# First and cross attention in one pipeline of 128 tiles, statistics of x made inside it by GpSimd, and a fused text product in the quantised part

### What does this kernel compute?

```python
x = x + _L0_attn_ref(_layernorm(x), Wq, Wk, Wv, rel_table, gamma, beta)      # 64 tiles "a0"
x = x + _L0_xattn_ref(_layernorm(x), ctx_768, wq, bq, wk, bk, wv, bv, wo, bo)  # 64 tiles "x0"
x = x + _L0_ffn_ref(_layernorm(x), ...)
x = x + _L1_attn_ref(_layernorm(x), ...)                                     # causal, 64 tiles "a1"
x = x + _L1_xattn_ref(_layernorm(x), ctx_768, ...)                           # quantised part
x = x + _L1_ffn_ref(_layernorm(x), ...)

# inside _L1_xattn_ref; W is made ternary, the input is rounded to 8 bits by one scale of the whole tensor
i_scale = max(max(abs(x)), 1e-8) / 127
qx = clip(round(x / i_scale), -128, 127)
out = (qx @ qW.T) * (w_scale * i_scale) + b
fused = bitnet_linear(text_embeddings, W_txt, b_txt)
for Wa, ba in ((W_att0, b_att0), (W_att1, b_att1)):
    kv = bitnet_linear(image_embeds, Wa, ba); k = concatenate([kv, kv])
    attn = softmax(fused @ k.T / sqrt(e))
    fused = fused + 0.1 * attn @ k
```

### What was edited?

The two attentions become one block with T = 128 tiles: `attention(..., ("a0", "x0"))`. Tiles 0 to 63 follow the first attention, tiles 64 to 127 the cross attention on the x that the first has updated. VectorE's `bn_stats` of x stays (now with a semaphore); GpSimd combines it in batches of eight tiles (`variance_x`), ScalarE takes the root, VectorE inverts it. One `mean_and_rstd` block goes. The causal attention also makes row maxima and minima of x on VectorE (two reductions for each quad), and its context product comes one step later. From these and mean and rstd `input_scale` gets the maximum of the normalised x. `turn_x`, `quantise` and `bit_linear` become one block, `text_product`. In the quantised attention the sums of the exponentials move from ScalarE's accumulator to a reduction on VectorE, and two updates become one.

```diff
--- before.py
+++ after.py
...
     def tile(s, lag):
-        return s - lag if 0 <= s - lag < NT else None
+        return s - lag if 0 <= s - lag < T else None
+
+    def first(s, lag):
+        return s - lag if 0 <= s - lag < NP else None
+
+    def second(s, lag):
+        return s - lag - NP if 0 <= s - lag - NP < NT else None
 
...
-                n, i = chunk(s, 2)
+                n, i = chunk(s, 3)
...
+                if paired:
                     b = batch(s, 12)
                     if b is not None:
                         root_o(b)
+                    b = batch(s, 28)
+                    if b is not None:
+                        root_x(b)
                     for half in range(2):
                         b = batch(s, 14 + half)
                         if b is not None:
                             normalise_o(2 * b + half)
...
+            def root_x(b):
+                r = slice(8 * b, 8 * b + 8)
+                act.wait_ge(s_lv, b + 1)
+                act.activation(rstd[:, r], var[:, r], ACT.Sqrt).then_inc(s_lr, 1)
...
+
+            def first_stats(t):
+                dve.wait_ge(s_xo, t // 4 + 1)
+                dve.bn_stats(st6[:, t, :], x[:, t, :]).then_inc(s_xs, 1)
+
+            def invert_x(b):
+                r = slice(8 * b, 8 * b + 8)
+                dve.wait_ge(s_lr, b + 1)
+                dve.reciprocal(rstd[:, r], rstd[:, r]).then_inc(s_ln, 1)
+
+            def extremes(g, kind):
+                v, at = x[:, 4 * g:4 * g + 4, :], slice(4 * g, 4 * g + 4)
+                dve.wait_ge(s_x, 4 * g + 4)
+                dve.tensor_reduce(out=sb["x_max" if kind == ALU.max else "x_min"][:, at], in_=v, axis=AX.X, op=kind)
...
+                        invert_x(b)
+                t = second(s, 5)
+                if t is not None:
+                    stats(t)
+                for lag, kind in ((9, ALU.max), (11, ALU.min)):
+                    g = quad(s, -lag)
+                    if causal and g is not None:
+                        extremes(g, kind)
                 t = tile(s, 0)
...
@@ -619,10 +666,27 @@
 
             def normalise_tile(t):
                 after(pool, s_turn, t // 4)
-                ins = pool.tensor_scalar(xn[:, t % 4, :], x[:, t, :], sb["mean"][:, t:t + 1], sb["rstd"][:, t:t + 1],
-                                         ALU.subtract, ALU.mult)
+                if t >= NP:
+                    pool.wait_ge(s_ln, (t - NP) // 8 + 1)
+                u = t % NT
+                ins = pool.tensor_scalar(xn[:, t % 4, :], x[:, u, :], mean[:, u:u + 1], rstd[:, u:u + 1], ALU.subtract, ALU.mult)
                 if t % 4 == 3:
...
+            def variance_x(b):
+                r = slice(8 * b, 8 * b + 8)
+                pool.wait_ge(s_xs, 8 * b + 8)
+                pool.tensor_tensor(mean[:, r], st6[:, r, 1], st6[:, r, 4], ALU.add)
+                pool.tensor_tensor(dif[:, r], st6[:, r, 1], st6[:, r, 4], ALU.subtract)
+                pool.tensor_tensor(var[:, r], st6[:, r, 2], st6[:, r, 5], ALU.add).then_inc(s_lm, 1)
+                pool.wait_ge(s_lm, b + 1)
+                pool.tensor_scalar(mean[:, r], mean[:, r], 0.5, None, ALU.mult)
+                pool.tensor_tensor(dif[:, r], dif[:, r], dif[:, r], ALU.mult)
+                pool.tensor_scalar(var[:, r], var[:, r], 1.0 / DIM, LN_EPS, ALU.mult, ALU.add).then_inc(s_lh, 1)
+                pool.wait_ge(s_lh, b + 1)
+                pool.tensor_scalar(dif[:, r], dif[:, r], 0.25, None, ALU.mult).then_inc(s_lq, 1)
+                pool.wait_ge(s_lq, b + 1)
+                pool.tensor_tensor(var[:, r], var[:, r], dif[:, r], ALU.add).then_inc(s_lv, 1)
 
             def add_mb(t):
                 g, j = t // 4, t % 4
...
-                t = tile(s, 3)
+                g = quad(s, 5)
+                if g is not None and g >= NPQ:
+                    add_bias(g - NPQ)
+                t = first(s, 3)
                 if t is not None:
                     add_mb(t)
-                g = quad(s, -8)
...
-            dve.tensor_reduce(out=sb["amax"][:], in_=sb["stat"][:], axis=AX.X, op=ALU.max).then_inc(s_max, 1)
+            values = sb["stat"][:]
+            if tag == "text":
+                above, below = sb["dif"][:], sb["var"][:]
+                dve.tensor_tensor(above, sb["x_max"][:], sb["mean"][:], ALU.subtract)
+                dve.tensor_tensor(below, sb["mean"][:], sb["x_min"][:], ALU.subtract).then_inc(s_dist, 1)
+                dve.wait_ge(s_dist, 1)
+                dve.tensor_tensor(above, above, below, ALU.max).then_inc(s_far, 1)
+                dve.wait_ge(s_far, 1)
+                dve.tensor_tensor(above, above, sb["rstd"][:], ALU.mult).then_inc(s_norm, 1)
+                dve.wait_ge(s_norm, 1)
+                values = above
+            dve.tensor_reduce(out=sb["amax"][:], in_=values, axis=AX.X, op=ALU.max).then_inc(s_max, 1)
...
+def text_product(nc, sb, ps, sem):
+
+
+    s_norm, s_turn, s_round, s_quant, s_prod, s_out = (sem("t_" + n) for n in (
+        "normed", "turned", "rounded", "quantised", "product", "ready"))
+    x, xn, rnd = sb["x"], sb["xn4"], sb["hT4"]
+    qt = sb["sT"].bitcast(BF16)[:, :, 0:512]
+    TB, PB = ps[0:2], ps[2:4]
+    w = slice(WS["txt"], WS["txt"] + 1)
+
+    def at(s, lag):
+        return s - lag if 0 <= s - lag < NG else None
+
...
     with nc.Block() as block:
+        @block.vector
+        def _(dve):
+            def normalise(g):
+                after(dve, s_turn, g - 1)
+                for j in range(4):
+                    t = 4 * g + j
+                    ins = dve.tensor_scalar(xn[:, g % 2, j, :], x[:, t, :], sb["mean"][:, t:t + 1], sb["rstd"][:, t:t + 1],
+                                            ALU.subtract, ALU.mult)
+                ins.then_inc(s_norm, 1)
+
+            def clip(g):
+                dve.wait_ge(s_round, g + 1)
+                after(dve, s_prod, g - 1)
+                dve.tensor_scalar(qt[:, g % 2, :], rnd[:, g % 2, :], ROUND, 127.0, ALU.subtract, ALU.min).then_inc(s_quant, 1)
+
+            for s in range(NG + 3):
+                g = at(s, 0)
+                if g is not None:
+                    normalise(g)
+                g = at(s, 3)
+                if g is not None:
+                    clip(g)
...
+            def round_x(g):
+                act.wait_ge(s_turn, g + 1)
+                after(act, s_quant, g - 1)
+                act.activation(rnd[:, g % 2, :], TB[g % 2][:, :], ACT.Identity, bias=sb["roundc"][:, 0:1],
+                               scale=sb["inv"][:, 0:1]).then_inc(s_round, 1)
+
+            def scale_out(g):
+                act.wait_ge(s_prod, g + 1)
+                act.activation(sb["G3"][:, 512 * g:512 * g + 512], PB[g % 2][:, :], ACT.Identity, bias=sb["bb_txt"][:, 0:1],
+                               scale=sb["osc"][:, w]).then_inc(s_out, 1)
+
+            for s in range(NG + 5):
+                g = at(s, 2)
+                if g is not None:
+                    round_x(g)
+                g = at(s, 5)
+                if g is not None:
+                    scale_out(g)
...
@@ -1177,11 +1250,9 @@
             def exps(u):
                 act.wait_ge(s_m, u + 1)
                 after(act, s_pt, u - 3)
-                after(act, s_p, u - 1)
                 for j in range(4):
                     n = slice(SEQ * j, SEQ * j + SEQ)
-                    ins = act.activation(st[:, u % 4, n], SS[u % 2][:, n], ACT.Exp, bias=mx[:, u % 2, j:j + 1], scale=1.0,
-                                         accum_out=sm[:, u % 2, j:j + 1])
+                    ins = act.activation(st[:, u % 4, n], SS[u % 2][:, n], ACT.Exp, bias=mx[:, u % 2, j:j + 1], scale=1.0)
                 ins.then_inc(s_e, 1)
...
                 dve.wait_ge(s_e, u + 1)
+                after(dve, s_p, u - 1)
+                dve.tensor_reduce(out=sm[:, u % 2, :], in_=tiles(st[:, u % 4, :]), axis=AX.X, op=ALU.add).then_inc(s_su, 1)
+                dve.wait_ge(s_su, u + 1)
...
                 dve.wait_ge(s_o, u + 1)
-                v = fused[:, tokens(u)].rearrange("p (i o n) -> p i o n", i=2, o=2)
-                for odd in range(2):
-                    ins = dve.scalar_tensor_tensor(out=v[:, :, odd], in0=OO[odd][:, 0:2 * P].rearrange("p (i n) -> p i n", i=2),
-                                                   scalar=0.1, in1=v[:, :, odd], op0=ALU.mult, op1=ALU.add)
-                ins.then_inc(s_u, 1)
+                v = fused[:, tokens(u)].rearrange("p (o n) -> p o n", o=2)
+                dve.scalar_tensor_tensor(out=v, in0=sb["banks"][:, 4:6, 0:2 * P], scalar=0.1, in1=v, op0=ALU.mult,
+                                         op1=ALU.add).then_inc(s_u, 1)
...
-        attention(nc, sb, ps, sem, "a0", loaded, d)
-        next_phase()
-        mean_and_rstd(nc, sb, ps, sem, "ln2", LN_EPS)
-        attention(nc, sb, ps, sem, "x0")
+        attention(nc, sb, ps, sem, ("a0", "x0"), loaded, d)
         next_phase()
```

(87 more changed lines are left out.)

216 lines of the change are left out of this document (85 added, 131 removed).

### Where does the old version spend its time?

How to read it: one execution, slowest core, us unless ns; L and a number is a source line. 1 busy time by engine, 2 the same in 40 slices (tenths; PEclk the granted TensorE clock), 3 DMA queues, 4 the chain that set the end, 5 groups by cost and what they waited for, 6 DMA issues and landing times. The chain is left out here.

```text
span 1604.8 us, 45347 instructions
## 1 busy us (share of the span) xinstructions
PE 1394.3 (87%) x18469; PEld 916.3 (57%) x18469; DVE 1182.0 (74%) x2498; ACT 840.3 (52%) x1460; POOL 518.9 (32%) x557
## 2 busy tenths in 40 slices
PE   4999998599999969987999999964776587899998
PEld 1777776377777733334667677741553144566665
DVE  5788889488888858974787788985457987456564
ACT  1567666355555427753766656536674275333431
POOL 1255653432323056704554636300232001322100
PEclk9999999799999979997999999956797697999999
DMA  6113110011010000000000000000000000332433
GB/s 242 22 19 77 41 20 14 4 20 20 18 21 18 15 1 1 1 1 8 15 16 17 15 17 19 9 0 1 2 3 2 0 1 1 84 93 68 115 88 94
DMA packets 25275, 49.01 MB, mean 31 GB/s; under 512 B 7280, under 2 KB 8304, under 8 KB 24432
## 3 DMA queue, kind: packets, MB, share of 16 engines
q1 hardware_dynamic: 25072, 46.14, 11.7%
HBM read 29.59 MB, written 4.72 MB: 21 GB/s over the span
## 5 line engine op out<-in xcount | busy, mean ns | idle before, releaser
L472 DVE TENSOR_REDUCE sb_ring<-banks 128x16 f32<-128x1024 f32 x192 | 234.3, 1221 | 72.6 <-PE banks L233 46.9
L384 ACT ACTIVATE sb_ring<-banks 128x1024 f32<-128x1024 f32 x192 | 196.5, 1024 | 147.5 <-PE banks L257 144.6
L475 DVE TENSOR_TENSOR sb_ring<-banks,sb_ring 128x1024 f32<-128x1024 f32 x192 | 235.1, 1224 | 6.6
L273 PE MATMUL banks<-sb_ring 128*64 128x18 f32 x6144 | 215.4, 213 | 3.3 <-DVE sb_ring L486 3.3
L273 PEld LDWEIGHTS banks<-sb_ring 128*64 128x64 f32 x6144 | 197.1, 139 | 33.2 <-issue 32.4
L257 PE MATMUL banks<-sb_pack_first,sb_ring 128*128 128x128 f32 x1536 | 209.8, 280 | 1.6 <-DVE sb_ring L475 1.6
L257 PEld LDWEIGHTS banks<-sb_pack_first,sb_ring 128*128 128x128 f32 x1536 | 171.4, 142 | 53.4 <-issue 49.4
L616 POOL TENSOR_SCALAR sb_ring<-sb_x,sb_mean,sb_rstd 128x128 f32<-128x128 f32 x112 | 87.5, 792 | 212.5 <-PE banks L198 212.5
L233 PE MATMUL banks<-sb_G,sb_ring 32*64 32x256 f32 x3072 | 133.8, 404 | 9.2 <-DVE sb_ring L475 6.4
L1709 POOL TENSOR_SCALAR sb_ring<-sb_x,sb_mean,sb_rstd 128x128 f32<-128x128 f32 x56 | 45.6, 827 | 240.0 <-PE banks L1536 240.0
L1610 ACT ACTIVATE sb_ring<-banks 128x512 f32<-128x512 f32 x80 | 47.8, 597 | 127.8 <-PE banks L1559 127.8
(11 more groups left out here) (258 smaller groups left out, 2685.0 us busy)
## 6 DMA issues: line engine op xcount, KB each, us to landing
sb_G<-scratch_comb SPq DMA_DIRECT2D x64, 256.0 KB, 5.6
sb_G<-sb_ring SPq DMA_DIRECT2D x720, 16.0 KB
sb_x<-in_x SPq DMA_DIRECT2D x8, 512.0 KB, 8.0
out_x<-sb_x SPq DMA_DIRECT2D x8, 512.0 KB
sb_G<-in_ctxT SPq DMA_DIRECT2D x4, 768.0 KB, 5.2
sb_G<-in_pack_early SPq DMA_DIRECT2D x1, 2688.0 KB, 15.9
sb_pack_rest<-in_pack_rest SPq DMA_DIRECT2D x1, 2399.5 KB, 20.9
scratch_comb<-sb_ring SPq DMA_DIRECT2D x8, 64.0 KB, 1.5
```

What stands on the lines that cost most here:

```text
L273: mm = pe.matmul(OB[h, 2 * VW * c:2 * VW * c + 2 * VW], lhsT=pt[:, t % 2, P * c + 64 * b:P * c + 64 * b + 64], rhs=vb[:, g % 2, j, b, c, : ...
L384: act.activation(pt[:, t % 2, :].rearrange("p (g n) -> p g n", g=2), sb["banks"][:, 4:6, :], ACT.Exp).then_inc(s_exp, 1)
L472: dve.tensor_reduce(out=nmx[:, t % 2, :].rearrange("p (g h) -> p g h", g=4), in_=scores, axis=AX.X, op=ALU.max).then_inc(s_max, 1)
L475: dve.tensor_tensor(heads(sx[:, t % 2, :]), scores, nmx[:, t % 2, :].rearrange("p (g h) -> p g h", g=4) .unsqueeze(3).to_broadcast([P, 4, ...
```

### What were the times without the change?

| what | value |
|---|---|
| time, median of 3 runs | 1606.71 us (1606.36 to 1611.07) |
| the profiled execution | 1606.55 us, span 1604.8 us |
| busy over the span | TensorE 87%, VectorE 74%, ScalarE 52%, GpSimd 32% |
| 20 to 281 us (first attention) | TensorE 252.14, VectorE 216.98, ScalarE 165.11, GpSimd 118.89 us busy; clock 0.99 |
| 281 to 316 us (between the two) | TensorE 18.49, VectorE 14.85, ScalarE 12.44, GpSimd 18.24 us; clock 0.69 |
| 335 to 560 us (cross attention) | TensorE 223.75, VectorE 191.63, ScalarE 117.51, GpSimd 50.49 us; clock 1.00 |
| four tiles of the cross attention | score maxima at 324.77 and 340.59 us |
| 1052 to 1110 us (statistics and text) | TensorE 30.00, VectorE 46.06, ScalarE 31.06 us; clock 0.50 |
| 1110 to 1230 us (quantised attention) | TensorE 84.64, VectorE 62.14, ScalarE 73.12, GpSimd 36.31 us; clock 0.90 |

### What happened to the run time?

Run time went down by 4.1%.

The kernel takes 1539.9 us (median of 4, 1538.13 to 1544.58) against 1606.53 us for the kernel before in the same rounds. The ratio is 0.9585, with a 95% interval from 0.9556 to 0.9615: 66.6 us less. The forecast was 1562 us, 1544 to 1584, so the kernel became faster by more than the range allowed. The profiled execution of the kernel after is the slowest of its four, 1544.58 us; the one of the kernel before took 1606.55 us.

What follows compares the result with a forecast made beforehand. It took TensorE and VectorE together to pace an attention tile. From 1606.7 us it took 26 for the seam, 18 for the text part and 8 for the quantised attention, and added 7 for the causal attention: 1562 us, range 1544 to 1584.

Steps and rivals of the forecast that it cites:

- the four terms: Forecast changes: seam 26 us less, text part 18 less, quantised attention 8 less, causal attention 7 more.
- the seam: Between first and cross attention: 31 us go, 5 charged for leftovers and new statistics run inside, net 26 us less.
- the text part: First normalisation to quantised attention: 53.2 us become 35 (quads 23, filling and draining 7, input scale 5), 18 less.
- the quantised attention: Accumulator reads cost 0.32 us a step, 10 us over 32 steps; 8 taken since VectorE may take the lead.
- the causal attention: 32 new reductions cost 0 to 22 us; 7 more charged, after a little back from the later context product.
- a little back: In the causal attention: an unsized small gain from the later context product, already counted within the 7 us charge.
- The rival for a slower time: Joined pipeline paced by GpSimd, 0.7 us more for each of 128 tiles, causal reductions all show: 1660 us; slower 0.03.
- four cautious deductions: Allowances: 5 us for seam leftovers and statistics, 5 input scale, 2 VectorE's lead in quantised attention, 7 causal reductions.

### Why was the prediction wrong?

The kernel became faster by 66.6 us (62.0 by the profiled executions, of which the one of the kernel after is the slowest of four), and 45 were forecast. Each of the four terms had the right sign, and each was sized too cautiously: by the traces 5 us too little for the seam, 5 for the text part, 4 for the quantised attention, and 2.5 us too much charged for the causal attention.

**Main cause.** Half of the gain is the seam between the first and the cross attention. Three tiles across it took 43.2 us and take 11.1. Between them TensorE was busy 18.49 of 35 us at a granted clock of 0.69; joined, it is busy 19.00 of 19 us at 1.00. With this seam alone put back in the kernel after, the two attentions again as blocks of their own with the statistics between them, the time rose from 1539.9 to 1572.05 us, 31 us by the ratios. The prediction saw the 31 us and took off 5 for the last quads' leftovers and the new statistics, which now run inside the pipeline. This charge is the step that failed. From the last tile of the first attention to the last tile of the cross attention the time fell by 31.9 us (283.3 to 251.5), so the charge was next to nothing: VectorE had 219 of 261 us busy and took the extra work up. Even with the statistics combined on VectorE and not on GpSimd the kernel took 1537.5 us, no difference that the interval shows.

**Text part.** Forecast 18 us less, measured 22.7 (53.2 to 30.5). The quad in the loop took 1.36 us, close to the estimate of 1.42. Mis-sized were what surrounds it: filling and draining took 5.4 us where 7 were put down (the whole product 27.2 us, 1032.99 to 1060.21, and not 30), and the input scale 3.3 where 5 were. With the text part in its four old blocks again, and without the reductions that only the fused part needs, the stretch took as long as before (56.6 us from the statistics on, where the kernel after takes 33.5).

**Quantised attention.** Forecast 8 us less, measured 12.2. The prediction held that ScalarE's accumulator reads lie on the chain from one step's scores over the exponentials to the next scores, and that was right: a step fell from 3.15 to 2.79 us, 0.36 where 0.32 was put down, and with the accumulator reads put back the kernel took 1550.91 us, 9.8 us more by the ratios. What failed is the deduction of 2 us, because VectorE with the sums might take the lead. The sums (0.41 us) run under the exponentials, and VectorE still waits 0.86 us in a step for TensorE.

**Causal attention.** Forecast 7 us more, measured 4.5, and this closeness hides two errors that cancel in part. The later context product was called "a little back", but it is worth 9 us: with it two steps behind the rounding, as before, the kernel took 1549.64 us, and TensorE waited 4.63 us for GpSimd's first rounded piece. And the 32 new reductions, the row maxima and minima of x on VectorE, cost 13.5 us in the trace (322.2 against 308.7 us), less by the measured times: without them and with the old text part the kernel was 12.9 us slower, where the text part alone is 23.1, which leaves 10 us. They cost it not because they "show" in part, as the prediction had it, but through TensorE's clock. Of the 32, 26 cost 2.1 us together. The six in the last steps before the tiles end cost 11.4 us in the trace: without them (a kernel that leaves twelve tiles out of the text part's scale) the time was 1530.41 us, 10.1 us less by the ratios, and TensorE stayed at full clock up to the last tile. With them VectorE is late with the shifted scores, TensorE waits 1.29 us where it waits 0.69 without them, then runs at 0.50 for the last four tiles and the drain, and its eight transposes take 1.91 us in place of 1.04.

**The rival for a slower time** was that GpSimd, with bias, statistics and normalisation on one queue, would pace the joined pipeline, up to 1660 us. It did not come: GpSimd is busy 136.72 of 261 us there, and nearly all tiles took 3.3 to 4.3 us as before (behind the first tiles the longest is 5.00 us, at the joint).

The range was too narrow on its low side: four cautious deductions (5, 5, 2 and 7 us) were treated as if they were the middle of what could happen, and all leaned the same way.

### What carries over to other kernels?

Read the price of a seam between two pipelines of the same shape from the distance of like operations across it, here 43.2 us for three tiles of 3.9. Here each stage's input was ready batch by batch, nearly all of it came back on joining, and the small work on an engine with 16% of slack cost nothing that was seen. Price an added operation by the step it lands in. The same 0.6 us was almost free in most steps, and cost 1 to 2 us apiece in the last ones, where it made TensorE wait longer and the clock fell. Running these six reductions behind the last tile might avoid that; it wasn't tried.

### What did the runs show of the hardware?

In the kernel after the clock did not come back with work. From 986 to 1006 us TensorE is shown busy 20.00 of 20 us and the granted clock stays at 0.50, and it stays there to the end of the drain at 1026 us. The Trainium skill, in "TensorE: Matmul & The Clock Gate", Part 1, says that the throttled state is the default and that activity releases it. The seam agrees (clock 0.69 in the idle stretch from 281 to 316 us before, 1.00 from 281 to 300 us after), but this stretch does not follow that rule as far as the profile's busy time tells, whose matmul ends are modelled, and here the measurement decides.

In two kernels with nearly the same causal attention it did come back. With the context product one step earlier the clock is 0.50 from 997 to 999 us, 1.00 from 1001 to 1006, and falls twice more; with the accumulator reads put back it is 0.50 from 986 to 1006 us and 1.00 from 1008 to 1013. What brings it back there and not here stays open.

When it falls varies between kernels that differ little. In five kernels with all 32 reductions it fell before the last tile. With the seam or the accumulator put back it fell where it does in the kernel after (last intervals 6.8, 6.0 and 6.8 us); with the earlier context product they are 5.52, 4.70 and 5.53 us, and with the statistics on VectorE only the last one is long (6.64 us). In the kernel before and in the two with no reductions in those steps it did not.

In each of the five the first fall came right behind a wait of TensorE for the subtraction of 1.19 to 1.29 us, and in the three kernels without a fall the longest such wait is 0.69 us. But a wait of that length is not enough: with the statistics on VectorE TensorE waited 1.28 us at 981 us and the clock stayed at 1.00; it fell behind the next one, 1.19 us, at 990 us. Each kernel has one trace, so it is open how much of this varies between executions of one and the same kernel.
